# A graph layer on one core: 28 instead of 24 chunks of edges ordered by target, and x blocks placed by a plan

### What is the reference?

```python
h = jnp.maximum(_layernorm(x, axis=-1), 0.0)
# called with idx_i = src, idx_j = dst, f_ij = edge_attr_20, rcut_ij = edge_weight
h = h @ W_in2f
Wij = ssp(f_ij @ W_f1 + b_f1) @ W_f2 + b_f2          # ssp(t) = softplus(t) - log 2
Wij = Wij * rcut_ij[:, None]
x_ij = h[idx_j] * Wij
agg = jax.ops.segment_sum(x_ij, idx_i, num_segments=n_atoms)
out = ssp(agg @ W_o1 + b_o1) @ W_o2 + b_o2
x = x + out
```

### Which lines change?

The edges of 28 chunks are sorted by src instead of those of 24, so the three cuts come after 28, 35 and 42 chunks instead of 31, 37 and 43. Scratch for this takes the place of two more chunks of rows_io (SCRATCH 19 instead of 21, PLACES 3 instead of 4), and the gathers wait for the sorted indices at chunk 19 instead of 21. A plan made at build time gives each x block a slot: ahead of the first agg block now stand six x loads (five into work_sb, and one over a pair of chunks, which waits until 30 chunks are scattered) instead of two. Beside each block m the plan takes the next pair of chunks, from a certain m on, or the slot of a stored block.

```diff
-CLEARS_FIRST = 18
+CLEARS_FIRST = 24
-NATURAL = 25
+NATURAL = 21
-SCRATCH = 21
-PLACES = 4
+SCRATCH = 19
+PLACES = 3
-X_MORE = XEARLY + XWORK
-LATE = BLOCKS - XSLOTS
-X_AHEAD = 2
+X_AHEAD = 1
+X_LAST = 84
+def plan_x():
+    slot_of, pair, spent = list(range(XEARLY + XFIRST)), XFIRST, 0
+    slot_of += [XEARLY + XROWS + k for k in range(XWORK)]
+    ahead = [(XEARLY + XFIRST + k, None, None) for k in range(XWORK)]
+    beside = []
+    while pair < XFIRST + X_AHEAD:
+        ahead.append((len(slot_of), pair, None))
+        slot_of.append(XEARLY + pair)
+        pair += 1
+    for m in range(BLOCKS):
+        if m <= EAGER:
+            goal, base = BLOCKS, len(slot_of)
+        else:
+            goal = min(BLOCKS, base + -(-(m - EAGER) * (BLOCKS - base) // (X_LAST - EAGER)))
+        now = []
+        while len(slot_of) < goal:
+            block = len(slot_of)
+            if pair < XROWS and m >= PAIR_BLOCKS * (pair - CUT_CHUNKS[0] // 2):
+                now.append((block, pair, None))
+                slot_of.append(XEARLY + pair)
+                pair += 1
+            elif spent <= m - 3:
+                now.append((block, None, spent))
+                slot_of.append(slot_of[spent])
+                spent += 1
+            else:
+                break
+        base = len(slot_of) if m <= EAGER else base
+        beside.append(now)
+    assert len(slot_of) == BLOCKS
+    return slot_of, ahead, beside
-            def load_x_over_rows(m, pair):
-                sp.wait_ge(sum_ps, 2 * pair + 3)
-                for j in range(TPC):
-                    sp.wait_ge(scattered[j], 16 * (2 * pair + 2))
-                load_x(m, m)
+            def load_x_after(m, pair, spent):
+                if pair is not None:
+                    sp.wait_ge(sum_ps, 2 * pair + 3)
+                    for j in range(TPC):
+                        sp.wait_ge(scattered[j], 16 * (2 * pair + 2))
+                if spent is not None:
+                    sp.wait_ge(stored[spent % FLIGHTS], 16 * (spent // FLIGHTS + 1))
+                load_x(m)
-            for _ in range(X_AHEAD):
-                fill_next()
+            for load in x_ahead:
+                load_x_after(*load)
-            def refills(m):
-                eager = max(0, min(m, EAGER) - 3)
-                return min(LATE, eager + max(0, m - EAGER) * (LATE - EAGER + 3) // (XSLOTS + LATE - EAGER - 14))
                         if k < CUTS:
                             low_final(k)
                         else:
-                            while waiting:
-                                fill_next()
                             sp.wait_ge(agg_done, 1)
-                refill(min(refills(m), waiting[0] + FLIGHTS - XSLOTS) if waiting else refills(m))
-                if waiting and m >= PAIR_BLOCKS * (waiting[0] - X_MORE - CUT_CHUNKS[0] // 2):
-                    fill_next()
+                for load in x_beside[m]:
+                    load_x_after(*load)
```

More of the change, by code:

```diff
@@ L190, in gnn_layer @@
         x_work = [work_sb[:, k * BLOCK : (k + 1) * BLOCK] for k in range(XWORK)]
-        x_sb = x_early + x_rows[0:XFIRST] + x_work + x_rows[XFIRST:]
+        x_tiles = x_early + x_rows + x_work
+        x_slot, x_ahead, x_beside = plan_x()
+        x_sb = [x_tiles[k] for k in x_slot]
         agg_in_sb = [edge_sb[:, k * BLOCK : (k + 1) * BLOCK] for k in range(ASLOTS)]
@@ L408, in _, with load_x @@
                     clear(zb)
-            def load_x(m, k):
+            def load_x(m):
                 if m >= FLIGHTS:
                     sp.wait_ge(x_in[m % FLIGHTS], 16 * (m // FLIGHTS))
-                sp.dma_start(x_sb[k], block_rows(x, m)).then_inc(x_in[m % FLIGHTS], 16)
+                sp.dma_start(x_sb[m], block_rows(x, m)).then_inc(x_in[m % FLIGHTS], 16)
             sp.wait_ge(s_moved, 16)
@@ L419, in _ @@
                 if X_FROM <= n < X_FROM + XEARLY:
-                    load_x(n - X_FROM, n - X_FROM)
+                    load_x(n - X_FROM)
                 if n > NATURAL:
@@ L426, in load_agg @@
                 sp.dma_start(agg_in_sb[k], block_rows(agg, m)).then_inc(agg_in[k], 16)
-            def load_x_over_rows(m, pair):
-                sp.wait_ge(sum_ps, 2 * pair + 3)
-                for j in range(TPC):
-                    sp.wait_ge(scattered[j], 16 * (2 * pair + 2))
-                load_x(m, m)
+            def load_x_after(m, pair, spent):
[6 more added lines that the diff above has]
+                load_x(m)
             for m in range(XEARLY, XEARLY + XFIRST):
-                load_x_over_rows(m, m - XEARLY)
+                load_x_after(m, m - XEARLY, None)
             sp.wait_ge(fT_sb, CHUNKS)
@@ L455, in store @@
                     sp.wait_ge(stored[m % FLIGHTS], 16 * (m // FLIGHTS))
-                sp.dma_start(block_rows(out, m)[new:P, :], x_sb[m % XSLOTS][new:P, :]).then_inc(stored[m % FLIGHTS], 16)
-            def refills(m):
-                eager = max(0, min(m, EAGER) - 3)
-                return min(LATE, eager + max(0, m - EAGER) * (LATE - EAGER + 3) // (XSLOTS + LATE - EAGER - 14))
[L462 to L469, removed]
+                sp.dma_start(block_rows(out, m)[new:P, :], x_sb[m][new:P, :]).then_inc(stored[m % FLIGHTS], 16)
+            sent, asked = 0, ASLOTS
             def low_final(k):
@@ L500, in _ @@
                     sent += 1
-                refill(min(refills(m), waiting[0] + FLIGHTS - XSLOTS) if waiting else refills(m))
-                if waiting and m >= PAIR_BLOCKS * (waiting[0] - X_MORE - CUT_CHUNKS[0] // 2):
-                    fill_next()
-            assert late == LATE
+                for load in x_beside[m]:
+                    load_x_after(*load)
             for m in range(sent, BLOCKS):
@@ L559, in _ @@
                 gp.wait_ge(x_in[m % FLIGHTS], 16 * (m // FLIGHTS + 1))
-                rows = x_sb[m % XSLOTS].rearrange("p (r d) -> p r d", d=D)
+                rows = x_sb[m].rearrange("p (r d) -> p r d", d=D)
                 gp.tensor_tensor(rows, rows, bo2_rows[:, :].rearrange("p (a d) -> p a d", a=1).to_broadcast([P, RPP, D]), ALU.add).then_inc(biased, 1)
@@ L1226, in add_rows @@
                 dve.wait_ge(o_ps, b + 1)
-                rows = x_sb[m % XSLOTS][:, k * CHUNK : (k + 1) * CHUNK]
+                rows = x_sb[m][:, k * CHUNK : (k + 1) * CHUNK]
                 dve.tensor_tensor(rows, ps_o[b % RING][:, :], rows, ALU.add).then_inc(added, 1)
```

### Where does the old version spend its time?

The page is one execution under the profiler, slowest core; times in us unless marked ns, Lnnn a source line. Parts: engine busy times, 40 slices in busy tenths (PEclk is TensorE's granted clock), DMA queues, the critical chain, the costliest instruction groups (busy, mean ns, idle before and its releaser), DMA issues.

```text
span 891.5 us, 17119 instructions
## 1 busy us (share of the span) xinstructions
PE 727.1 (82%) x5202; PEld 632.5 (71%) x5202; DVE 630.0 (71%) x2032; ACT 528.4 (59%) x988; POOL 601.6 (67%) x450
## 2 busy tenths in 40 slices
PE   1474999999999999999998297739875799789885
PEld 1133877888787777778777296739775699789885
DVE  8995778778787787877666085418564488769875
ACT  2443466656666665665654185518564488679874
POOL 7777777777776778888768877777724454545540
PEclk9998899999999999999999698869898799989998
DMA  6898999998337765555784799999999999999998
GB/s 167 280 356 293 394 409 372 363 355 333 95 54 166 149 124 67 82 71 77 168 228 67 201 333 360 357 347 331 359 348 382 364 410 418 418 417 419 420 420 332
DMA packets 105754, 251.95 MB, mean 283 GB/s; under 512 B 22314, under 2 KB 52121, under 8 KB 99438
## 3 DMA queue, kind: packets, MB, share of 16 engines
q1 hardware_dynamic: 71214, 225.74, 67.0%
q0 software_dynamic: 34496, 25.72, 18.5%
HBM read 133.53 MB, written 117.87 MB: 282 GB/s over the span
## 4 chain that ended last, share of the span: by engine, by line
PE 38%; DMA 25%; ACT 12%; POOL 9%; issue 6%; DVE 6%; SPq 3%; ACTq 1%; DVEq 0%; POOLq 0%
PE bank L715 14%; DMA agg<-rows_io,agg_idx 10%; DMA edge_sb<-agg 9%; POOL agg L550 9%; PE bank L752 5%; PE bank L856 5%; DMA rows_io<-in_x_dram 4%; ACT work_sb L625 4%; PE bank L764 4%; DVE rows_io L1145 3%; ACT work_sb L599 3%; PE bank L702 3%; PE ps_mask L715 2%; ACT work_sb L603 2%; PE bank L708 2%
## 5 line engine op out<-in xcount | busy, mean ns | idle before, releaser
L550 POOL DMA_INDIRECT agg<-rows_io,agg_idx x196 | 304.6, 1554 | 87.7 <-issue 48.3
L1218 DVE SCALAR_TENSOR_TENSOR act<-act,bank 128x512 f32<-128x512 f32 x196 | 134.8, 688 | 139.3 <-ACT act L678 136.0
L536 POOL DMA_INDIRECT rows_io<-in_x_dram,dst_idx x196 | 190.4, 972 | 61.3 <-issue 59.4
L673 ACT ACTIVATE act<-bank,ln 128x512 f32<-128x512 f32 x196 | 134.8, 688 | 134.8 <-PE bank L856 132.3
L856 PE MATMUL bank<-ident,edge_sb 128*128 128x128 f32 x784 | 125.7, 286 | 84.0 <-DMA edge_sb<-agg 84.0
L715 PE MATMUL bank<-wo,act 128*128 128x128 f32 x1176 | 161.9, 283 | 0.2 <-DVE act L1218 0.2
L715 PEld LDWEIGHTS bank<-wo,act 128*128 128x128 f32 x1176 | 156.8, 200 | 4.4 <-issue 0.4
L856 PEld LDWEIGHTS bank<-ident,edge_sb 128*128 128x128 f32 x784 | 96.7, 148 | 88.6 <-DMA edge_sb<-agg 66.4
L678 ACT ACTIVATE act<-act,half 128x512 f32<-128x512 f32 x196 | 139.5, 712 | 0.0
L561 POOL TENSOR_TENSOR rows_io<-rows_io,bo_rows 128x1024 f32<-128x1024 f32 x29 | 68.6, 2370 | 97.4 <-DMA rows_io<-in_x_dram 97.3
L741 PE MATMUL bank<-work_sb 128*128 128x512 f32 (+3 forms) x392 | 115.7, 438 | 0.4 <-DVE work_sb L1046 0.4
(11 more groups left out here) (164 smaller groups left out, 1170.5 us busy)
## 6 DMA issues: line engine op xcount, KB each, us to landing
agg<-clear_sb SPq DMA_DIRECT2D x49, 1024.0 KB
edge_sb<-agg SPq DMA_DIRECT2D x98, 512.0 KB, 14.6
rows_io<-in_x_dram SPq DMA_DIRECT2D x62, 512.0 KB, 11.2
out_dram<-rows_io SPq DMA_DIRECT2D x62, 512.0 KB, 13.5
edge_sb<-src_padded SPq DMA_DIRECT2D x49, 256.0 KB, 4.3
clear_sb<-in_x_dram SPq DMA_DIRECT2D x21, 512.0 KB, 13.3
out_dram<-clear_sb SPq DMA_DIRECT2D x21, 512.0 KB, 12.2
work_sb<-in_x_dram SPq DMA_DIRECT2D x12, 512.0 KB, 9.4
```

The costliest lines, as they stand in the source:

```text
L536: gp.indirect_dma_start(rows_io[:, t * D : (t + 1) * D], None, x[:, :], bass.IndirectOffsetOnAxis(dst_idx[:, t : t + 1], 0)).then_inc(gath ...
L550: gp.indirect_dma_start(agg[:, :], bass.IndirectOffsetOnAxis(agg_idx[:, t : t + 1], 0), rows_io[:, t * D : (t + 1) * D], None, compute_op= ...
L673: act.activation(act2[u % RING][:, :], ps_z2[u % RING][:, :], ACT.Exp, bias=ln2[:, :]).then_inc(exp2, 1)
L1218: dve.scalar_tensor_tensor(act2[k][:, :], act2[k][:, :], LOG_CAP, ps_z2[k][:, :], ALU.min, ALU.max).then_inc(act2_sb, 1)
```

### What were the times without the change?

| what | us |
|---|---|
| median of 3 runs (889.71 to 891.0) | 890.29 |
| the profiled execution's own time | 893.28 |
| its span in the trace | 891.5 |
| PE busy | 727.1 (82%) |
| PE weight loads | 632.5 (71%) |
| DVE busy | 630.0 (71%) |
| ACT busy | 528.4 (59%) |
| POOL (GpSimd) busy | 601.6 (67%) |

### What did the forecast say?

It took the kernel to wait for its scatter with idle DMA before the node stage and to be DMA-bound from 500 us; 4 us and 5 us sum to about 9, less 1.5 us, giving 882.5 us, between 872 and 893.

### Faster or slower?

About level: a run takes 0.44% less time than it did.

| | us |
|---|---|
| before, median of 19 runs | 890.92 (888.6 to 894.45) |
| after, median of 19 runs | 886.87 (885.03 to 890.03) |
| ratio | 0.9956, 95% interval 0.9944 to 0.9967 |
| span of the profiled execution, before and after | 891.5 and 884.3 |

The change makes the kernel 4 us faster, about half of the 8 us predicted.

The account below looks back on a forecast made before the run.

Parts of the forecast that it names:

- the loads that come later in the plan: Node stage: 1.5 us taken off the sum for these loads and for the more crowded start of the stage.
- the longer prologue: Before the edge loop: four more chunks of places cost 5 us, other work on the moved part some 2 us.
- the end of the edge loop: Between edge loop and node stage: the edge loop ends near 496.5 us, the first agg load follows at about 499 us.
- the earlier cuts: GpSimd's scatter ahead of the first agg load: four tiles fewer than 124 are done about 7 us sooner, near 495.5 us.
- the first agg load 4 us sooner: Start of the node stage: first agg load at about 499 us instead of 502.9 us, 4 us of the sum.
- four x loads in a stretch of idle DMA: Before the first agg load: four more x blocks, 2.1 MB, use idle DMA and take 5 us out of the full stretch.
- from 500 us on the DMA engines are busy nearly throughout: Node stage: from 500 us the kernel is bound by DMA, full at 310 to 404 GB/s, with PE starved.
- The stall of the gathers: Edge loop: gathers wait at chunk 19 for later indices, GpSimd stalls 10 us or so, about 896 us; chance of slower 0.15.

### Why the prediction had the direction right and the size and the mechanism wrong

**The main cause of the measured gain** is the order in which the plan asks for the x blocks, to which the prediction gave no gain: it took 1.5 us off for the loads that come later in the plan and for the more crowded start. With the plan alone, and 24 chunks sorted as before, the kernel takes 882.33 us (ratio 0.9897), 9 us less than before; the four more sorted chunks then take about 5 us back, which leaves the 4 us measured.

The one part of the plan's gain that is shown by itself is a wait. The kernel before let its x loads share 20 semaphores in turn, and its order brought the load of a block soon behind that of the block 20 earlier; SyncE's one queue, which also carries the agg loads and the stores, then stopped until the earlier load had landed, in four waits of 35.4 us in all. With nothing changed but a ring of 36 semaphores for x loads, these waits vanish and the old kernel takes 887.68 us (ratio 0.9955), 4 us less. It is 4 and not 35 us because the DMA engines mostly had enough in flight meanwhile: in the longest wait they moved 358 GB/s with it and without it. The plan asks for the blocks in order, so no load waits for one just issued. Of the other 5 us about 1 comes from the four x loads asked for ahead of the first agg block, if anything (0.9897 against 0.9910 without them, with intervals that overlap); the rest, which may go with x loads spread more evenly over the blocks, isn't isolated.

That a waiting load stops what follows is what the trace of the kernel before shows: between x loads at 631.21 and 647.45 us only one agg load and one store went out. The Trainium skill says in "DMA: Bandwidth & Descriptors", section "Anatomy of one DMA — SWDGE (gpsimd) path", that the DMA engines do not wait on semaphores, and that a wait happens on the issuing sequencer before dispatch; the trace agrees, with 13.9 us in which SyncE's queue stood while the DMA engines kept moving data.

**Four more sorted chunks are a loss.** Sorted alone, with the old x order, they make the kernel 2 us slower (892.33 us, 1.0022, interval 1.0006 to 1.0037); on top of the plan they cost about 5 us (0.9956 against 0.9897). Which part of the longer prologue costs that much isn't isolated. The prediction booked the longer prologue at 7 us and the end of the edge loop at 496.5 us; measured were 498.0 instead of 489.5 us, so this term was nearly right. What it set against it, the earlier cuts, was not. It had the first agg load 4 us sooner and counted these 4 us as gain. The load came 1.0 us sooner, as SyncE first waits for the end of the edge loop and then issues six x loads; and PE, which needs the first agg block, began the node stage 4.9 us later (511.60 instead of 506.74 us). With the cuts put back to 31, 37 and 43 chunks the changed kernel takes 887.97 us, 1 us more, with intervals that overlap, although the first agg load then goes out 6.3 us later.

**The step that failed in the sum** is, beside those 4 us, the one that gave 5 us to four x loads in a stretch of idle DMA. Three of these loads go into work_sb, and none of them is asked for before the edge loop ends. That end moved 8.5 us later while the first agg load hardly moved, so only 3.9 instead of 13.4 us were left between them, and from 470 to 500 us the DMA engines carried 68 instead of 88 GB/s. The prediction's own times already left too little: from 496.5 us, its end of the edge loop, to 499 us, its first agg load, 404 GB/s move 1.0 of the 2.1 MB. With two x loads instead of six ahead of the first agg load the changed kernel takes 886.13 us, the same as with six within the intervals. So neither of the two gains in the sum, 4 us and 5 us, is found in the runs beyond about 1 us; the gain came from the later x loads, and that the direction was right is luck.

**What held:** from 500 us on the DMA engines are busy nearly throughout, at shares of 1.00 to 1.11 in the windows of the kernel before. That they and not the start of PE set the pace fits the changed kernel with two x loads ahead: PE's first transposes came 7 us sooner, and the time did not change beyond its interval. From 700 to 760 us PE was full as well, with 59 of 60 us. The stall of the gathers, which the prediction named as the way to a slower kernel, did not come: GpSimd's waits between the 196 gathers are the same before and after, none above 0.3 us (waits of GpSimd: us in total, times, longest us; first the kernel before):

```profile
POOL rows_io L536 <- issue: 59.4, 195, 0.3
```

```profile
POOL rows_io L549 <- issue: 59.4, 195, 0.3
```

**How it could have been seen.** The waits of SyncE's queue, sorted by what it waited for, showed 35.4 us for landing x loads in the kernel before, and the diff replaced exactly the code that orders these loads. That gives the place; the size comes from what the DMA engines failed to move meanwhile. The prediction read the start of the stage and took what follows as one full stretch of DMA, though the rates of 378 GB/s from 660 to 700 us and 394 from 700 to 760, when the scatter was over, stood below the 419 GB/s that the same engines moved from 790 us on.

### What carries over to other kernels?

A ring of semaphores for loads costs nothing only as long as loads go out in the order of the ring or the ring is longer than the reordering reaches, as 36 were here; where a reordering puts slot m and slot m + ring next to each other, the reuse becomes a wait for a load just issued, and on a queue that also carries other traffic it stops all of that. What such a wait costs is what the DMA engines fail to move meanwhile: here 4 us for 35.4 us of waits. An idle stretch can't be filled by loads whose buffers come free at its start if the same change moves that start. And where a change has two parts, price each alone: here one gave 9 us and the other took 5 back.

### What did the runs show of the hardware that was not expected?

The DMA engines move data at two levels in this kernel, and the busy share is higher at the lower one. While GpSimd scatters tiles of 128 rows they move 359 GB/s at a busy share of 1.11; once the scatter is over (its last tile starts at 649.7 us in the kernel after) they move 419 GB/s at 1.03. Three windows of the kernel after, with the DMA share and the GB/s in the last two columns:

```profile
640.00:650.00 10.00, 8.38 (x70) 7.93 (x70) 5.20 (x9) 6.49 (x10) 7.92 (x6) 1.00 1.11 359
660.00:670.00 10.00, 9.55 (x80) 9.09 (x79) 7.72 (x13) 7.78 (x13) 4.84 (x3) 1.00 1.03 419
800.00:850.00 50.00, 44.88 (x395) 43.74 (x394) 42.33 (x66) 42.46 (x66) 28.27 (x12) 1.00 1.03 419
```

A busy share near 1 does not tell the two apart, only the rate does. That the scatter is what lowers the rate is read from the time at which it steps up; no run takes the scatter away. The Trainium skill, in "DMA: Bandwidth & Descriptors", section "Where 436 GB/s comes from", puts the ceiling of the SBUF ports at 435 GB/s; the 419 GB/s here lie 4% below it.
